# Two-layer decoder with a mixture of experts on one core: the order of transposes and products in the expert loop, and where the scatter of results waits

## The diff under test

In each step TensorE now first transposes the hidden rows of tile i-1 and the tokens of tile i+1, then runs gate and up of tile i one behind the other, then down of tile i-1. ScalarE and VectorE take the tokens of tile i+1 ahead of the gate weights of tile i+1. The row numbers have four places instead of two, so their computation waits for no scatter; the wait for scatter i-1 now stands ahead of scatter i.

```diff
--- before.py
+++ after.py
@@ -326,7 +326,7 @@
         before16 = late.cut(P, dt=BF16)
         ones16 = late.cut(P, dt=BF16)
         tok_rows = late.cut(2, NT, dt=U32)
-        y_ids = late.cut(2, dt=U32)
+        y_ids = late.cut(4, dt=U32)
         chosen = late.cut(NT, NE)
         etiles = late.cut(NE)
         eends = late.cut(NE)
@@ -645,11 +645,9 @@
 
             def m_ids(i):
 
-                slot = i % 2
+                slot, place = i % 2, i % 4
                 pool.wait_ge(G[f"m_x{slot}"], 16 * (i // 2 + 1))
-                if i >= 2:
-                    pool.wait_ge(G[f"m_st{slot}"], 16 * (i // 2))
-                g.tensor_scalar(y_ids[:, slot:slot + 1], xg[:, slot, E:E + 1], xg[:, slot, E + 1:E + 2], None, ALU.add).then_inc(G["m_ids"], 1)
+                g.tensor_scalar(y_ids[:, place:place + 1], xg[:, slot, E:E + 1], xg[:, slot, E + 1:E + 2], None, ALU.add).then_inc(G["m_ids"], 1)
 
 
             m_ids(0)
@@ -657,11 +655,11 @@
                 slot = i % 2
                 if i + 1 < TILES:
                     m_ids(i + 1)
-                else:
+                pool.wait_ge(G["m_ids"], i + 1)
+                if i >= 1:
                     pool.wait_ge(G[f"m_st{1 - slot}"], 16 * ((i + 1) // 2))
-                pool.wait_ge(G["m_ids"], i + 1)
                 pool.wait_ge(G["m_y_sb"], i + 1)
-                g.indirect_dma_start(ys, bass.IndirectOffsetOnAxis(ap=y_ids[:, slot:slot + 1], axis=0),
+                g.indirect_dma_start(ys, bass.IndirectOffsetOnAxis(ap=y_ids[:, i % 4:i % 4 + 1], axis=0),
                                      yt[:, slot, :], None).then_inc(G[f"m_st{slot}"], 16)
 
             for t in range(NT):
@@ -1037,14 +1035,15 @@
                 hi(mw[HI][:, n:n + 1, :], w_all[:, bass.ds(e, 1), n * KT * FI:(n + 1) * KT * FI], "m_w_hi")
 
             def m_step(i, h, slot, first=False, last=False, used=True):
+                if not last:
+                    m_tokens(i + 1, 1 - slot)
+                    e = expert(i + 1)
                 act.wait_ge(G["m_g"], i + 1)
                 if not first:
                     act.wait_ge(G["m_h"], i)
                 a.activation(sa, PS[0][:, :], ACT.Silu).then_inc(G["m_silu"], 1)
                 if not last:
-                    e = expert(i + 1)
                     m_weights(e, 0)
-                    m_tokens(i + 1, 1 - slot)
                     act.wait_ge(G["m_u"], i + 1)
                     m_weights(e, 1)
                 if not first:
@@ -2376,12 +2375,12 @@
                 ins.then_inc(G["m_y"], 1)
 
             def m_step(i, h, slot, first=False, last=False, free=True):
-                pe.wait_ge(G["m_xT_lo"], i + 1)
-                m_half(i, 0, slot, "m_g")
                 if not first:
                     m_hiddenT(i - 1)
+                pe.wait_ge(G["m_xT_lo"], i + 1)
                 if not last:
                     m_tokens(1 - slot, (h + (2 if slot else 1)) * 16)
+                m_half(i, 0, slot, "m_g")
                 m_half(i, 1, slot, "m_u")
                 if not first:
                     m_down(i - 1, expert(i - 1), free)
```

## What the kernel has to compute

```python
E, TOPK, H, I = (8, 2, 256, 512)
logits = 30.0 * jnp.tanh((x @ w_gate) / 30.0)
probs = jax.nn.softmax(logits, axis=-1)
_, idx = jax.lax.top_k(probs, TOPK)
mask = jax.nn.one_hot(idx, E, dtype=probs.dtype).sum(-2)
weights = probs * mask
out = jnp.zeros_like(x)
for e in range(E):
    h = jax.nn.silu(x @ w1[e]) * (x @ w3[e])
    out = out + h @ w2[e] * weights[:, e:e + 1]
```

## Baseline

| | us |
|---|---|
| median of 3 runs (lowest, highest) | 798.17 (795.62, 800.41) |
| the profiled execution, its own time | 801.73 |
| its span in the profile | 799.9 |
| TensorE busy in 700 to 720 us, 720 to 740 us of the span | 19.29, 18.84 |
| VectorE busy there | 13.90, 14.27 |
| ScalarE busy there | 12.14, 11.42 |
| GpSimd busy there | 6.36, 6.44 |
| granted TensorE clock there, as a share of full speed | 1.00, 1.00 |

### Its profile

The page is one execution under the profiler, slowest core; times in us unless marked ns, Lnnn a source line. Parts: engine busy times, 40 slices in busy tenths (PEclk is TensorE's granted clock), DMA queues, the critical chain, the costliest instruction groups (busy, mean ns, idle before and its releaser), DMA issues.

```text
span 799.9 us, 13833 instructions
## 1 busy us (share of the span) xinstructions
PE 662.8 (83%) x4776; PEld 537.7 (67%) x4777; DVE 493.8 (62%) x1134; ACT 431.4 (54%) x1114; POOL 205.9 (26%) x353
## 2 busy tenths in 40 slices
PE   5887879999999999769879999996885089999960
PEld 4665679988988988535456777775664077777750
DVE  1676765676585674577556565654376556767735
ACT  3888845564564474458676564644311156565622
POOL 2454500040000000101223343433024413333324
PEclk9999999999999999979999999999996589999995
DMA  8994000220302200160110000000941211111114
GB/s 307 375 324 114 1 1 2 83 83 25 112 30 76 90 1 1 58 206 1 33 48 1 1 2 1 2 1 1 374 178 41 80 28 46 47 46 46 46 40 151
DMA packets 31922, 62.03 MB, mean 78 GB/s; under 512 B 2452, under 2 KB 26776, under 8 KB 29624
## 3 DMA queue, kind: packets, MB, share of 16 engines
q1 hardware_dynamic: 29848, 56.04, 20.7%
q0 software_dynamic: 2016, 5.22, 1.9%
HBM read 45.80 MB, written 15.55 MB: 77 GB/s over the span
## 4 chain that ended last, share of the span: by engine, by line
PE 45%; ACT 19%; DVE 17%; DMA 7%; issue 5%; POOL 4%; SPq 1%; another core or an unknown queue 0%; POOLq 0%; ACTq 0%; DVEq 0%
PE banks L1683 25%; PE bank L1683 21%; ACT arena L728 5%; ACT arena L968 5%; DVE U_split L1167 4%; DMA ys<-arena 4%; ACT U_split L747 3%; DMA arena<-xs 2%; DVE mx L1121 1%; DVE dmx L1449 1%; POOL arena L652 1%; ACT arena L975 1%; POOL xs L642 1%; DVE arena L1406 1%; ACT arena L766 1%
## 5 line engine op out<-in xcount | busy, mean ns | idle before, releaser
L1683 PE MATMUL banks<-U_split 128*128 128x512 f32 (+1 forms) x616 | 148.7, 354 | 5.4 <-DVE U_split L1167 2.6
L1683 PE MATMUL bank<-U_split 128*128 128x256 f32 (+1 forms) x864 | 115.7, 290 | 17.5 <-DVE U_split L1167 16.1
L1683 PEld LDWEIGHTS bank<-U_split 128*128 128x128 f32 x864 | 108.7, 194 | 22.2 <-issue 16.5
L747 ACT ACTIVATE U_split<-arena 128x1024 fp32r (+6 forms) x122 | 97.2, 821 | 28.8 <-DVE arena L1602 11.5
L1683 PEld LDWEIGHTS banks<-U_split 128*128 128x128 f32 x616 | 97.0, 190 | 22.8 <-issue 7.4
L1683 PE MATMUL banks<-cst,arena 128*128 128x128 f32 (+1 forms) x594 | 87.9, 279 | 25.4 <-DMA arena<-xs 19.7
L1683 PEld LDWEIGHTS banks<-cst,arena 128*128 128x128 f32 (+1 forms) x594 | 68.7, 142 | 40.3 <-issue 17.1
L544 POOL TENSOR_SCALAR rstd<-mv 128x1 f32<-128x1 f32 x48 | 11.8, 246 | 324.5 <-DVE mv L1099 301.8
L1683 PE MATMUL banks<-arena 128*128 (+4 forms) x632 | 84.8, 382 | 8.3 <-ACT arena L968 5.0
L968 ACT ACTIVATE arena<-banks,dmx 128x128 f32<-128x128 f32 (+1 forms) x128 | 52.1, 419 | 55.1 <-DVE dmx L1449 55.1
L617 POOL TENSOR_SCALAR arena<-arena,dri 128x128 f32<-128x128 f32 (+1 forms) x128 | 52.4, 428 | 92.0 <-DVE dri L1417 92.0
(11 more groups left out here) (216 smaller groups left out, 1174.1 us busy)
## 6 DMA issues: line engine op xcount, KB each, us to landing
arena<-in_w_exp SPq DMA_DIRECT2D x8, 1536.0 KB, 14.2
xs<-arena SPq DMA_DIRECT2D x8, 1032.0 KB, 14.1
arena<-in_ctxT SPq DMA_DIRECT2D x4, 1601.0 KB, 7.1
arena<-in_ctx SPq DMA_DIRECT2D x4, 1536.0 KB
arena<-in_w_f SPq DMA_DIRECT2D x3, 1024.0 KB, 11.8
arena<-xs SPq DMA_DIRECT2D x23, 129.0 KB
w_x<-in_w_x SPq DMA_DIRECT2D x9, 256.0 KB, 7.5
arena<-in_w_oh SPq DMA_DIRECT2D x1, 2048.0 KB, 8.1
```

The costliest lines, as they stand in the source:

```text
L747: a.activation(r32(out), src, ACT.Copy, **k).then_inc(G[s], 1)
L1683: return nc.tensor.matmul(o, w, x, start=start, stop=stop, **k)
```

## A guess before measuring

It took the wait from gate product through SiLU, weight splits, hidden rows and transposes to the next gate product as the bound: 6.35 us a tile instead of 5.62, 0.73 x 22 = 16 us longer, so 814 us, range 807 to 820.

## On the chip

Run time went up by 1.1%.

The changed kernel takes 805.05 us (median of 8 runs, 803.22 to 813.87); the kernel before took 797.70 us over its 8 runs beside it. The ratio is 1.0111, with a 95% interval of 1.008 to 1.0142: the change makes the kernel slower by 1.1%, 7.4 us. The prediction had the direction and the ring that costs the time, but 814 us, and its range of 807 to 820 us lies above the measurement.

A forecast was written before the change was run, and what follows sets the result against it.

The forecast's parts named there:

- the ring that costs the time: Expert stage: gate product, SiLU, high part, low part, hidden rows, transposes, next gate product wait in turn; 6.35 us a tile.
- A new ring closes: Expert stage: hidden rows must be transposed before the next gate product, making TensorE wait about 1 us a tile.
- The length of the ring: Gate product to next gate product: 3.60 + 1.23 + 0.68 + 0.85 us, summed to 6.36 us a tile.
- handoffs of 0.1 us: Added handoff between engines, expected to about cancel against reading the expert number earlier on ScalarE.
- worthless beside the new order: GpSimd's row numbers no longer waiting for a scatter would gain nothing, as loads and scatters then have slack.
- the time in which TensorE idled: Expert stage before the change: TensorE idles 0.3 us a tile; row numbers not waiting for scatters could return about 7 us.
- The way to a faster kernel, 791 us: Hidden rows ready before TensorE ends the down product; TensorE alone sets 5.3 us a tile; chance of faster 0.05.
- The clock was expected to stay at full speed: TensorE's granted clock was 1.00 and would stay there after the change.
- the ring through DRAM: Kernel before: scatter, row numbers, row load, token transposes, down product, scatter again end last, at 5.62 us a tile.

## Afterwards

### Why the direction was right and the size wrong

The change made the kernel slower, 805.05 us against 797.70 (ratio 1.0111, interval 1.008 to 1.0142). The main cause is VectorE's order under the new TensorE order. The hidden rows of a tile are made behind the low part of the next gate weights, and TensorE now needs them before it may start the next gate product. With only these two VectorE operations swapped in the changed kernel, it took 790.64 us, 14.4 us less.

A tile here is one of 23 groups of 128 rows that the expert stage works through, and its period is the time from one SiLU to the next. The weights and the tokens are split into a rounded high part, made by ScalarE, and the remainder, the low part, made by VectorE.

**A new ring closes: right.** The prediction said that gate product, SiLU, high part, low part, hidden rows and transposes would follow one another within each tile and set its pace, with no transfer left in it. The chain of waits of the changed kernel runs through these, with no DMA in it. By the Trainium skill, PSUM — Partial Sum Buffer, Engine vs sequencer instructions, the queues of VectorE and ScalarE are strictly first in, first out. The trace agrees: VectorE idled 1.98 to 2.06 us a tile ahead of the low part, until ScalarE's high part was there, and the hidden rows, queued behind the low part, began 4.5 to 4.6 us after the gate product's start. With the two swapped they began 3.13 us after it, as soon as the up product was done.

**The length of the ring: wrong, and this is the step that put the forecast too high.** It was summed to 6.36 us; it measured 5.87 and 5.95 in two neighbouring tiles. Over the whole stage the period is 5.96 us, because the first one took 7.42; without it the mean is 5.89. Term by term, from one instruction's start to the next one's, in the tile of 5.87 us:

| term | predicted | changed kernel |
|---|---|---|
| gate product to SiLU | 1.68 | 1.67 |
| SiLU to high part | 0.72 | 0.50 |
| high part to low part | 1.20 | 1.19 |
| low part to hidden rows | 1.23 | 1.15 |
| hidden rows to transposes | 0.68 | 0.73 |
| six transposes to the next gate product | 0.85 | 0.63 |
| sum | 6.36 | 5.87 |

Two terms make up 0.44 of the 0.49 us. The transposes were priced by the busy time of their group, 0.85 us; that record includes the end of the last one, which overlaps the product behind it. The right price stood in the same trace: the next product started 0.61 us after the first transpose (715.98 to 716.59 us in the kernel before). By the Trainium skill, TensorE: Matmul & The Clock Gate, Step-by-step: what each phase is for, the drain of one matmul overlaps the fill of the next. The trace agrees, with a group of six that is busy for 0.87 us and is followed by the next product after 0.63.

The second term is the read of the expert number, which the change moved ahead of the wait for the gate product. The prediction let it cancel against handoffs of 0.1 us. It saved 0.22 us a tile, and the handoffs were within the other starts already. With the read put back behind SiLU the changed kernel took 813.57 us, 8.5 us more. That is close to the 814 us predicted, but partly by chance, since the read took 0.49 us there against 0.28 in the kernel before.

**The row-number part (four places for the row numbers of the results instead of two, so that their computation waits for no scatter) is worthless beside the new order: wrong.** With that part undone and the new order kept, the kernel took 814.48 us, 9.4 us more than with it. The new order moves the token transposes to the front of the step, 4.95 us ahead of the result rows where the old order had 3.57, and so lengthens the way from load to scatter. With the old row numbers that way ends last in most tiles, and the mean period is 6.40 us. In the old order, alone, the part brought 798.72 down to 792.00 us (ratio 0.9929, interval 0.9885 to 0.9972), at 5.33 us a tile. That is 6.7 us, near the 7 us that the prediction had put on the time in which TensorE idled. Slack after a change does not show that a part of the change is worthless: here it is what that part made.

By the Trainium skill, DMA: Bandwidth & Descriptors, Anatomy of one DMA — SWDGE (gpsimd) path, a transfer has a fixed part of about 2.0 us and a part of its bytes divided by 436e9 a second, which for 128 rows of 1 KB makes an estimated 2.3 us. The trace of the kernel with the new order and the old row numbers has 2.6 to 3.5 us for the scatters in its chain, more than that. The row loads there, issued by SyncE, took 1.9 to 2.1 us.

**The way to a faster kernel, 791 us: the right price, by a condition that the change did not meet.** The prediction allowed that the hidden rows might be ready before TensorE has finished the down product, and that TensorE alone would then set 5.3 us a tile. The change did not meet that condition; the swap of the two VectorE operations does, with 790.64 us and 5.36 us a tile. The match is partly luck. TensorE's own work, from start to start, is 2.88 us for gate and up, 1.72 for down and 0.61 for the transposes, 5.2 us together. In the kernel with the swap tiles of 5.1 to 5.2 us alternate with tiles of 5.5 to 5.7, and the chain of waits runs through the row load of every second tile, which waits for row numbers that GpSimd computes only behind a scatter. In the old order with the new row numbers alone (792.00 us, 5.33 us a tile) the gate product starts 0.12 to 0.14 us after VectorE's low part of the tokens, tile after tile. So TensorE alone set the pace over the whole stage in neither; both causes are read from the traces and no run removed them.

**The clock was expected to stay at full speed: right in the middle of the stage, wrong in its first tile.** The granted clock was 1.00 of full speed in 680 to 740 us, 2.4 GHz, before and after, though TensorE's busy share in 700 to 740 us fell from 95% to 91%. But in the first tile of the changed kernel TensorE waited 1.92 us for the hidden rows, and the granted clock was 0.92 in 639 to 640.5 us, before that wait, and 0.50, that is 1.2 GHz, in 643 to 646 us, behind it. The first period took 7.42 us, 1.5 us more than the later ones; in the kernel before it took 5.44 us, at a granted clock of 0.97 in 645 to 650 us. With the two VectorE operations swapped the clock was 1.00 from 640 us on, and the first period took 5.06 us. The late clock thus holds at most 1.5 of the 7.4 us, less what it cost the kernel before in its own first tile (0.50 in 640 to 645 us).

**The account.** Per tile, 5.62 us became 5.96. Cutting the ring through DRAM would by itself have given 5.33, so the new ring takes 0.63 us above that: 0.63 x 22 = 14 us, near the 14.4 us of the swap, with 2.0 us of it in the first tile (7.42 against 5.45 us). The new order shows no gain over the row numbers alone: 790.64 us with the swap against 792.00 us with the old order and the same row numbers, with overlapping intervals of their ratios to the kernel before (0.9838 to 0.9959, 0.9885 to 0.9972). What the new order would give with GpSimd's row numbers ahead of its scatter was not run. Of the two parts of the change, the row numbers were the one that brought a gain.

### What to carry to other kernels

Before an engine's work is moved ahead of another engine's product, follow the ring that it closes through the queue order of every engine in it; a result that is ready early is worth nothing behind a slow wait in a first in, first out queue. Add up such a ring from start to start, not from the busy times of groups of matmuls, whose end overlaps what comes next. Look at the first rounds of a loop as well as at its middle: a wait there can come with a lower clock that the middle never shows. Price each part of a change alone and together with the others, since one part can be what gives the other its slack.

### What the runs showed of the hardware

A read of one table entry from on-chip memory into a register of ScalarE takes time at the place in the queue where it stands: behind SiLU it delays the next operation by 0.22 us with a read of 0.28 us, and by 0.42 us with one of 0.49 us; ahead of the wait for the gate product it cost nothing that the period shows. Standing behind SiLU is not by itself what makes the read long: it stands there in the kernel before too, with a median of 0.28 us. Why it was longer in one kernel, in all but a few tiles, is open.

A view of the profile that puts a whole stretch on one engine can hide a dependency: matmul records of 20.00 us in each 20 us stood beside weight loads that idled 0.27 to 0.36 us a tile and started 0.13 us after a result of VectorE.
